# Token stage of a convolution, attention and experts kernel: another VectorE order at the drain of the first pass, a norm moved into the attention pass, the gate steps placed one expert earlier

## The chip, the cores and the metric

The kernel runs on the 8 cores of one Trainium2 chip. Every core works on one image of the batch of eight and nothing passes between cores. The metric is device microseconds of the slowest core; lower is better. Three runs of the kernel before took 1328.45, 1329.87 and 1331.12 us, median 1329.87 us.

## The reference

The whole is a deformable convolution block, then attention in which each of the 64 channels is a batch of its own, then a layer of eight experts with two of them taken per token. The change lies in the part from the second residual of the convolution block on:

```python
y = x + dcnv3(layer_norm(x, ln1_g, ln1_b), ...)
h = layer_norm(y, ln2_g, ln2_b)
h = gelu(h @ fc1_w.T + fc1_b)
x = y + (h @ fc2_w.T + fc2_b)            # u below, 3136 tokens x 64 channels a core
n = _ln_t(t)                             # norm "n"
Q = n @ Wq.T + bq; K = n @ Wk.T + bk; V = n @ Wv.T + bv
probs = softmax(einsum('bti,btj->btij', Q, K) / 8)
t = t + einsum('btij,btj->bti', probs, V)
xf = _ln_t(t)                            # norm "c"
probs = softmax(xf @ gate_w + gate_b); two largest of 8 kept per token
t = t + sum_e cw[:, e] * (gelu(xf @ W1[e] + b1[e]) @ W2[e] + b2[e])
```

So every token has its own 64x64 table of exponentials, and all eight experts are computed for every token, weighted by gates of which six are zero. All is float32.

## The kernel before, in words

Until about 979 us on the core shown a convolution stage runs (matmuls at L512), which the change does not touch. Then comes `token_stage`. No scheduler is at work in it: each engine has its own instruction list, written by loops, and runs it in order; semaphores with counts tie the lists together. PE is TensorE, DVE is VectorE, ACT is ScalarE, POOL is GpSimd; SP only issues DMAs.

The 3136 tokens lie in seven blocks: six of 512 tokens (4 columns of 128) and one of 64. The stage has three parts.

**First pass** (loop over t, L1374 on PE and L1744 on DVE). Block b passes in skewed steps through out projection, first residual (`first_sum`), norm "h", `fc1`, Gelu, `fc2`, second residual (`second_sum`), norm "n", transposes of the normed block (`n_transposes`, PE into the PSUM tile tr_n) and `nt_copy` (ACT) into nt, which the attention reads. A norm is five DVE instructions (`norm_first`, ending with the variance), a power on POOL (`rstd`) and a multiplication on DVE (`norm_second`, output tile xn). xn has two slots: "h" uses slot 0, "n" slot 1, so `norm_second("n", b)` waits until the transposes of block b-1 have read slot 1. tr_n is one bank, so `n_transposes(b)` waits for `nt_copy(b-1)`. When t is NTB+2, DVE does `prepare(0)` (the sign split of queries) and `first_diagonals` (four products qd of 128x512, which the first four units' scores read); only at the next t come norm n(5), second residual and norm of block 6.

**Attention pass** (loop over 49 units n of 64 tokens in groups q of four). Per unit: `scores(n)` (four 32-row matmuls into the four banks of s_ps), two exponentials on ACT, `sums(n)` into a_ps, `collect(n)` on DVE. The banks of s_ps lie over those of the first pass: row group r of s_ps uses tr_s, tr_h, tr_n and the first bank of fc_a for r = 0 to 3. Per group: `project(q+1)`, `prepare(q+1)`, the qd products on POOL (`diagonal`), `permute(q-1)` on PE and `attend(q-1)` on DVE. Near the end the expert layer is begun: `norm_first("c", 0)` at unit 42, `norm_second` at 43, `c_transposes(0)` at 45, `gate(0)` at 46, `gate_first(0)` on DVE at 47, `gate_second(0)` at 48. After the loop stand `collect(48)`, `attend(11)`, `attend(12)` and the norm of block 1, which feeds `c_transposes(1)`.

**Expert pass** (loop over blocks c, and in it over the eight experts e). `hidden(c, i)` multiplies experts 2i and 2i+1 with the normed block (fc_c), `hidden_gelu` on ACT writes he, `gated` on DVE multiplies he by the gates, and `expert(k)`, k = 8c+e, adds into the single bank moe_ps, with even e in its lower 64 columns of the array and odd e in the upper 64. PE issues `expert(k-3)` at step k. `expert(8c)` starts moe_ps anew with the rows of gt_f and waits for `moe_copy(c-1)` on ACT, which empties the bank. The gate steps of the next block run beside: `c_transposes(c+1)` (T_AT), `gate(c+1)` (L_AT), `gate_first` (nine DVE instructions), an exponential (`gate_exp`), `gate_second`, `gate_transposes(c+1)` (W_AT), `gate_copies`, a DMA to DRAM (g_dram) and from there, spread over 128 partitions, back into gates (four loads) and gt_f. Gelu and Exp need different tables of ACT, so each `gate_exp` has a table load before and one behind it. misc is one PSUM bank for the transposes and the gate logits. The helpers `mm` (L1196) and `A` (L1432) record most of PE's and ACT's instructions, so their lines stand for many steps, and tiles tell them apart.

Of the kernel before, what the change touches and what calls it, by code (L numbers as in the profile page):

```python
# [22 lines left out]
IMGS, H, W, C = 1, 56, 56, 64  # L23
# [147 lines left out]
def columns(b):  # L171

    return TILE_COLUMNS[b]
# [805 lines left out]
def token_stage(nc, d, samp_dram, g_dram, out, sem, tokens_in):  # L979
    with ExitStack() as ctx:  # L980
# [22 lines left out]
        xc = sb("xc2", [TP, 2, NT, C])  # L1003
        xsq = sb("xsq2", [TP, NT, C])
        stat = sb("stat2", [TP, 2, 4, NT])
        xn = sb("xn2", [TP, 2, NT, C])

        samp_t = sb("samp_t", [TP, 2 * TP])
        h_t = sb("h_t", [TP, 2 * TP])
# [85 lines left out]
        s_vs = sem("vst_ready")  # L1095
        s_pr = sem("prep_step")
        s_qd = sem("qd_ready")
        s_sc = sem("scores_filled")
        s_ex = sem("exp_done")
        s_r = sem("sums_filled")  # L1100
# [34 lines left out]
        PRS = 6  # L1135
        GATES = 8
        GWS = 4
        T_AT, L_AT, O_AT, W_AT = 0, 1, 4, 5
        T_UNIT, L_UNIT = NU - 4, NU - 3

        def mlp_out(b):
# [52 lines left out]
        def _(pe):  # L1194
# [34 lines left out]
            def n_transposes(b):  # L1229
                pe.wait_ge(s_xn, norm_number("n", b) + 1)  # L1230
                wait(pe, s_nt, b)
                transposes(tr_n, xn[:, 1], columns(b)).then_inc(s_tn, 1)

            def fc1(b):
                pe.wait_ge(s_thf, b + 1)
# [36 lines left out]
            def scores(n):  # L1272

                q, k = divmod(n, GU)
                if k == 0:
                    pe.wait_ge(s_ks, q + 1)
                    pe.wait_ge(s_qd, q + 1)
                if n == 0:
                    pe.wait_ge(s_nt, NTB)
                for r in range(4):  # L1280
                    if r % 2 == 0:
                        wait(pe, s_ex, 2 * (n - 1) + r // 2 + 1)
                    rows = slice(32 * r, 32 * (r + 1))
                    i = mm(s_ps[:, r, :], kst[rows, q % 2, k].rearrange("p h j -> p (h j)"), qd[rows, q % 2, k].rearrange("p t i -> p (t i)"))
                    if r % 2 == 1:
                        i.then_inc(s_sc, 1)
# [108 lines left out]
            for n in range(NU):  # L1395
                q, k = divmod(n, GU)
                scores(n)
                if k == 0 and q + 1 < NG:
                    project(q + 1)
                if n:  # L1400
                    sums(n - 1)
                if k == 2 and q >= 1:
                    permute(q - 1)
                if n == T_UNIT:
                    c_transposes(0)
                if n == L_UNIT:
                    gate(0)
            sums(NU - 1)
            permute(NG - 2)
            hidden(0, 0)  # L1410
            gate_transposes(0)
            permute(NG - 1)
            for c in range(NTB + 1):
                for e in range(E):
                    k = c * E + e
                    if 0 <= c < NTB and e % 2 == 0 and k:
                        hidden(c, e // 2)
                    if e == T_AT and c + 1 < NTB:
                        c_transposes(c + 1)
                    if e == L_AT and c + 1 < NTB:  # L1420
                        gate(c + 1)
                    if e == O_AT and c >= 1:
                        out_transposes(c - 1)
                    if e == W_AT and c + 1 < NTB:
                        gate_transposes(c + 1)
                    if 0 <= k - 3 < NTB * E:
                        expert(k - 3)

        @block.scalar
        def _(act):  # L1430
# [102 lines left out]
            for n in range(NU):  # L1533
                q, k = divmod(n, GU)
                exps(n, 0)
                exps(n, 1)
                if k == 0 and q + 1 < NG:
                    prepare(q + 1)
                if n == T_UNIT:
                    c_copy(0)  # L1540
                if n == L_UNIT + 1:
                    gate_exp(0)
            A(unread[:], half_power[:, 0:1], ACT.Gelu)
            gate_copies(0)
            for c in range(NTB + 1):
                for e in range(E):
                    if 0 <= c < NTB:
                        hidden_gelu(c * E + e)
                    if e == T_AT and c + 1 < NTB:
                        c_copy(c + 1)  # L1550
                    if e == 2 and c >= 1:
                        moe_copy(c - 1)
                    if e == 3 and c + 1 < NTB:
                        gate_exp(c + 1)
                    if e == W_AT and c + 1 < NTB:
                        gate_copies(c + 1)

        @block.vector
        def _(dve):
# [23 lines left out]
            def norm_second(kind, b):  # L1583
# [4 lines left out]
                if kind == "h":  # L1588
                    wait(dve, s_th, b)
                    slot_of = 0  # L1590
                elif kind == "n":
                    wait(dve, s_tn, b)
                    slot_of = 1
                else:
                    slot_of = b % 2
                    wait(dve, s_tc, b - 1)
                    if b < 2:
                        dve.wait_ge(s_tn, NTB)
# [32 lines left out]
            def first_diagonals():  # L1631

                dve.wait_ge(s_pr, PRS)
                for k in range(GU):
                    i = V.tensor_tensor(qd[:, 0, k], zq[:, k].unsqueeze(1).to_broadcast([TP, 8, C]),
                                        slot[:, 0].unsqueeze(2).to_broadcast([TP, 8, C]), ALU.mult)
                i.then_inc(s_qd, 1)

            def collect(n):
# [96 lines left out]
            for t in range(1, NTB + 5):  # L1736
# [8 lines left out]
                if t - 1 < NTB:  # L1745
                    norm_second("h", t - 1)
                if t - 4 == NTB - 1:
                    norm_second("n", NTB - 1)
                if t == 2:
                    zeros_and_ones()  # L1750
                if t == NTB + 2:
                    dve.wait_ge(s_late, LATE_CONSTS)
                    prepare(0)
                    first_diagonals()
            for n in range(NU):
                q, k = divmod(n, GU)
                if k == 1 and q + 1 < NG:
                    prepare(q + 1)
                if n == L_UNIT + 1:
                    gate_first(0)  # L1760
                if n == L_UNIT + 2:
                    gate_second(0)
                if n:
                    collect(n - 1)
# [3 lines left out]
                    norm_first("c", 0)  # L1768
                if n == T_UNIT - 2:
                    norm_second("c", 0)  # L1770
            collect(NU - 1)
            attend(NG - 2)
            attend(NG - 1)
            norm_first("c", 1)
            norm_second("c", 1)
            for c in range(NTB + 1):
                for e in range(E):
                    if e == 0 and 1 <= c + 2 < NTB:
                        if c + 2 >= NTB - 1:
                            dve.wait_ge(s_at, 3 * NG)  # L1780
                        norm_first("c", c + 2)
                    if e == 1 and 1 <= c + 2 < NTB:
                        norm_second("c", c + 2)
                    if e == 1 and c + 1 < NTB:
                        gate_first(c + 1)
                    if e == 3 and c + 1 < NTB:
                        gate_second(c + 1)
                    if e == 6 and c >= 1:
                        finish(c - 1)
# [4 lines left out]
        def _(pool):  # L1794
# [25 lines left out]
            for k, (kind, b) in enumerate(NORMS):  # L1820
# [2 lines left out]
                    for q in range(1, NG - 1):  # L1823
                        diagonal(q)
                rstd(k, columns(b))
                if (kind, b) == ("c", 0):
                    diagonal(NG - 1)
                if kind == "h":
                    bias_u(b)
# [71 lines left out]
```

## Time and profile before

| what | us |
|---|---|
| median of three runs | 1329.87 |
| the profiled execution's own time | 1331.78 |
| its span on core 5, the slowest | 1330.0 |
| spans of the eight cores | 1316.7 to 1330.0 |
| first matmul of the token stage | 979.34 |
| first scores | 1044.59 |
| expert(0) (first gt_f matmul) | 1225.38 |
| expert(8), expert(16) | 1242.99, 1258.61 |
| expert(40), expert(48) | 1304.59, 1319.39 |

All times in the text are microseconds from the start of the span on core 5. The profile's timeline merges equal neighbouring instructions of an engine into one row: start, length, engine, line, operation, what is written from what, shapes, and how many. In brackets stands the idle time of that engine ahead of the row and who ended it. A float32 matmul shows as two records, so "x8" is four matmuls. A releaser is inferred from semaphores; where several were waited for, the last one is named.

### The profile page before, as it was taken

Reading aid. Unit: us, or ns where it says so; the run is one execution under the profiler, and the core shown is the slowest. Engines: PE = TensorE matmul, PEld = TensorE weight load, DVE = VectorE, ACT = ScalarE, POOL = GpSimd, SP = SyncE. Lnnn points to the kernel's source line nnn. Section 1 sums busy time; section 2 is a strip of 40 time slices with the busy share of each in tenths; the row PEclk is TensorE's granted clock in tenths of the full one; section 3 lists DMA queues with packets and bytes.
Section 4 is the critical chain, followed back from the end, with each engine's and each line's share of the span. In section 5 each row is a group of like instructions: output and inputs, shape, how many; then the busy total and the mean of one; then the engine's idle time right before and its main releaser. Section 6 shows DMA issues by size and latency. Waiting matters only on the chain. (4 is left out here: it accounts for less than half of the span.)

```text
span 1330.0 us, 26005 instructions; the slowest of 8 cores (1316.7 to 1330.0 us)
## 1 busy us (share of the span) xinstructions
PE 1202.2 (90%) x9169; PEld 987.6 (74%) x9169; DVE 1135.7 (85%) x4090; ACT 1041.4 (78%) x1090; POOL 700.9 (53%) x867
## 2 busy tenths in 40 slices
PE   5798889899999899899999999999988799987997
PEld 2788888888888888898989898999976333323443
DVE  7699999999989998999999998999976587878663
ACT  3798898898897988899898888999933677764554
POOL 1899987777777764544555454555543132321000
PEclk9999999999999999999999999999977699997998
DMA  1888897798999999899989789899910000002444
GB/s 34 195 231 214 221 234 235 209 224 217 220 240 214 224 218 231 211 222 229 232 221 223 186 200 234 232 237 258 243 36 1 0 1 1 1 1 65 133 138 141
DMA packets 67995, 226.31 MB, mean 170 GB/s; under 512 B 24193, under 2 KB 26331, under 8 KB 67859
## 3 DMA queue, kind: packets, MB, share of 16 engines
q1 hardware_dynamic: 67864, 224.64, 67.1%
q8 instruction: 73, 1.20, 0.4%
q14 instruction: 58, 0.48, 0.1%
HBM read 221.09 MB, written 3.53 MB: 169 GB/s over the span
## 5 line engine op out<-in xcount | busy, mean ns | idle before, releaser
L512 PE MATMUL t_ps<-tab,hx 112*124 112x116 f32 (+1 forms) x7200 | 844.8, 277 | 64.6 <-DVE acc L840 48.6
L512 PEld LDWEIGHTS t_ps<-tab,hx 112*124 112x124 f32 (+1 forms) x7200 | 816.0, 191 | 101.6 <-DVE acc L840 80.0
L840 DVE CUSTOM_DVE_ANT_0 t_ps<-t_ps,hy 124x261 f32<-124x261 f32 (+1 forms) x1600 | 637.1, 460 | 61.0 <-PE t_ps L512 60.5
L621 ACT ACTIVATE ab<-ab,hat_bias 112x1488 f32<-112x1488 f32 (+1 forms) x336 | 461.3, 1407 | 50.4 <-DMA ab<-px_dram 49.0
L881 POOL TENSOR_TENSOR dy<-iota_y,py 128x522 f32<-128x522 f32 x224 | 221.2, 988 | 299.3 <-DVE hx L794 299.2
L840 DVE DVE_READ_ACCUMULATOR2_ANT acc<- 124x1 f32 (+1 forms) x1600 | 223.3, 140 | 0.0
L905 POOL TENSOR_TENSOR hy<-dy,mask 128x522 f32<-128x522 f32 x224 | 213.5, 974 | 6.0 <-ACT dy L615 4.1
L794 DVE TENSOR_SCALAR hx<-ab 112x1488 f32<-112x1488 f32 (+1 forms) x224 | 207.7, 927 | 8.5 <-ACT ab L621 8.4
L629 ACT ACTIVATE hx<-ab 112x1488 f32<-112x1488 f32 (+1 forms) x112 | 147.1, 1314 | 13.1 <-PE t_ps L512 13.0
L1432 ACT ACTIVATE e<-s_ps 128x1024 f32<-128x1024 f32 x98 | 95.1, 1023 | 39.0 <-PE s_ps L1196 39.0
L611 ACT ACTIVATE dy<-dy 128x1044 f32<-128x1044 f32 (+1 forms) x112 | 108.7, 970 | 12.4 <-POOL dy L881 12.1
L615 ACT ACTIVATE dy<-dy 128x1044 f32<-128x1044 f32 (+1 forms) x112 | 110.0, 983 | 3.6
L1812 POOL TENSOR_TENSOR qd<-zq,slot 128x512 f32<-128x512 f32 x45 | 45.5, 1042 | 108.5 <-DVE zq L1629 108.5
L1798 POOL TENSOR_TENSOR stat<-stat,half_power 128x4 f32<-128x4 f32 (+1 forms) x21 | 21.0, 1001 | 120.8 <-DVE stat L1581 120.8
L1196 PE MATMUL s_ps<-qd,kst 32*128 32x512 f32 x392 | 76.0, 673 | 6.5 <-POOL qd L1812 4.5
L933 POOL TENSOR_TENSOR x<-x,tap_product 64x224 f32<-64x224 f32 x96 | 67.0, 698 | 7.5
L1432 ACT ACTIVATE he<-fc_c,w_1b 128x512 f32<-128x512 f32 (+1 forms) x56 | 34.2, 640 | 39.9 <-PE fc_c L1196 39.8
L1718 DVE TENSOR_TENSOR he<-he,gates 128x512 f32<-128x512 f32 (+1 forms) x56 | 33.2, 630 | 37.0 <-ACT he L1432 21.3
L1196 PEld LDWEIGHTS s_ps<-qd,kst 32*128 32x128 f32 x392 | 23.3, 193 | 51.7 <-issue 27.7
L930 POOL TENSOR_TENSOR tap_product<-xpad,dw_taps 64x224 f32<-64x224 f32 x96 | 59.2, 617 | 4.0
L1643 DVE TENSOR_TENSOR y<-a_ps,slot 128x512 f32<-128x512 f32 x49 | 33.7, 687 | 29.0 <-PE a_ps L1196 29.0
L1196 PE MATMUL a_ps<-e,vst 128*32 128x512 f32 x392 | 54.3, 626 | 0.3 <-issue 0.3
(163 smaller groups left out, 904.0 us busy)
## 6 DMA issues: line engine op xcount, KB each, us to landing
ab<-px_dram SPq DMA_DIRECT2D x192, 651.0 KB, 7.3
ab<-px_dram SPq DMA_DIRECT2D x144, 504.0 KB, 6.6
gates<-g_dram SPq DMA_DIRECT2D x28, 512.0 KB, 7.3
px_dram<-px_raw SPq DMA_DIRECT2D x4, 279.0 KB
x_in<-in_x_dram SPq DMA_DIRECT2D x6, 128.0 KB, 8.6
s_in<-samp_dram SPq DMA_DIRECT2D x6, 128.0 KB, 9.1
out_dram<-o_sb SPq DMA_DIRECT2D x6, 128.0 KB, 7.6
px_dram<-px_raw SPq DMA_DIRECT2D x3, 216.0 KB
```

Of the source, the lines that this page charges most:

```text
L512: i = nc.tensor.matmul(t_ps[0:m, n % 2, p, 0:YC], hx[:, g % 2, first:first + m], tab[:, g * YC:(g + 1) * YC], start=True, stop=True)
L611: nc.scalar.activation(dy_of(u), dy_of(u), ACT.Abs).then_inc(s_da, 1)
L615: nc.scalar.activation(dy_of(u), dy_of(u), ACT.Relu, scale=-1.0, bias=1.0).then_inc(s_dr, 1)
L621: nc.scalar.activation(v, v, ACT.Abs, bias=hat_bias[:, 0:1]).then_inc(s_ab, 1)
L629: nc.scalar.activation(third(hx, u, 2), third(ab, u, 2), ACT.Relu, scale=-1.0, bias=1.0).then_inc(s_hxa, 1)
L794: V.tensor_scalar(third(hx, u, k), third(ab, u, k), 1.0, 0.0, ALU.subtract, ALU.min).then_inc(s_hx, 1)
L840: i = V.tensor_tensor_reduce(out=tv, in0=tv, in1=hy[0:m, g % 2, l], scale=1.0, scalar=0.0, op0=ALU.mult, op1=ALU.add, accum_out=acc[0:m, g ...
L881: i = Q.tensor_tensor(dy_of(u)[:, at], iota_y[0:LT, :].unsqueeze(1).unsqueeze(1).to_broadcast([LT, n, P, RY]), of_block(py, u)[:, at], ALU ...
L905: i = Q.tensor_tensor(hy[:, u % 2, at], dy_of(u)[:, at], of_block(mask, u)[:, at], ALU.mult)
L933: Q.tensor_tensor(dst, dst, over_tokens(vec[:, 2:3]) if k == 0 else product, ALU.add).then_inc(s_tap, 1)
L1196: return nc.tensor.matmul(dst, lhs, rhs, start=start, stop=stop, **kw)
L1432: return nc.scalar.activation(dst, src, f, **kw)
```

## The change

Seven edits, all in `token_stage`:

1. xn gets a third slot, and norm "n" alternates between slots 1 and 2 (`slot_of = 1 + b % 2`); `norm_second("n", b)` now waits for the transposes of block b-2 instead of b-1.
2. DVE's order at the drain: `prepare(0)` moves from behind norm n(5)'s first half to behind norm n(6)'s first half; then `norm_second("n", 6)`, then `first_diagonals`.
3. `scores(0)` waits for the first of the four qd products only (new semaphore s_qf), and its row groups 2 and 3 alone wait for the last `nt_copy` and the last Gelu; row groups 0 and 1 wait for the copies out of tr_s and tr_h.
4. The norm of block 1 moves into the attention pass: `norm_first("c", 1)` at unit 44, `norm_second("c", 1)` at 45. POOL makes its `rstd` ahead of `diagonal(12)`.
5. At the end of the attention pass: `gate_second(0)` moves from unit 48 to 47, `gate_transposes(0)` ahead of `sums(48)`, `hidden(0, 0)` ahead of `permute(11)`, `hidden(0, 1)` and `c_transposes(1)` ahead of the expert loop. ACT does `gate_copies(0)` ahead of the load of Gelu's table, then `hidden_gelu(0)` and `c_copy(1)`.
6. In the expert loop on PE: `c_transposes` goes two blocks ahead and to step 7, `gate` to step 0, `gate_transposes` to step 4.
7. On DVE `gate_first` goes to step 0, `gate_second` to step 2, the norm to steps 1 and 3; on ACT `gate_exp` to step 1, `gate_copies` to step 4, `c_copy` two blocks ahead to step 7.

```diff
-        xn = sb("xn2", [TP, 2, NT, C])
+        xn = sb("xn2", [TP, 3, NT, C])
...
-        T_AT, L_AT, O_AT, W_AT = 0, 1, 4, 5
+        T_AT, L_AT, O_AT, W_AT = 7, 0, 4, 4
...
-                transposes(tr_n, xn[:, 1], columns(b)).then_inc(s_tn, 1)
+                transposes(tr_n, xn[:, 1 + b % 2], columns(b)).then_inc(s_tn, 1)
...
                 if k == 0:
                     pe.wait_ge(s_ks, q + 1)
+                if n == 0:
+                    pe.wait_ge(s_tsf, NTB)
+                    pe.wait_ge(s_thf, NTB)
+                    pe.wait_ge(s_qf, 1)
+                elif k == 0 or n == 1:
                     pe.wait_ge(s_qd, q + 1)
-                if n == 0:
-                    pe.wait_ge(s_nt, NTB)
                 for r in range(4):
+                    if n == 0 and r == 2:
+                        pe.wait_ge(s_g1, 2 * NTB)
+                        pe.wait_ge(s_nt, NTB)
...
+            gate_transposes(0)
             sums(NU - 1)
+            hidden(0, 0)
             permute(NG - 2)
-            hidden(0, 0)
-            gate_transposes(0)
             permute(NG - 1)
+            hidden(0, 1)
+            c_transposes(1)
             for c in range(NTB + 1):
                 for e in range(E):
                     k = c * E + e
-                    if 0 <= c < NTB and e % 2 == 0 and k:
+                    if 0 <= c < NTB and e % 2 == 0 and k > 2:
                         hidden(c, e // 2)
-                    if e == T_AT and c + 1 < NTB:
-                        c_transposes(c + 1)
+                    if e == T_AT and c + 2 < NTB:
+                        c_transposes(c + 2)
...
+            gate_copies(0)
             A(unread[:], half_power[:, 0:1], ACT.Gelu)
-            gate_copies(0)
+            hidden_gelu(0)
+            c_copy(1)
...
-                    if 0 <= c < NTB:
+                    if 0 <= c < NTB and c * E + e:
                         hidden_gelu(c * E + e)
-                    if e == T_AT and c + 1 < NTB:
-                        c_copy(c + 1)
+                    if e == T_AT and c + 2 < NTB:
+                        c_copy(c + 2)
                     if e == 2 and c >= 1:
                         moe_copy(c - 1)
-                    if e == 3 and c + 1 < NTB:
+                    if e == 1 and c + 1 < NTB:
                         gate_exp(c + 1)
...
-                    wait(dve, s_tn, b)
-                    slot_of = 1
+                    wait(dve, s_tn, b - 1)
+                    slot_of = 1 + b % 2
...
+                    if k == 0:
+                        i.then_inc(s_qf, 1)
...
                 if t - 4 == NTB - 1:
+                    dve.wait_ge(s_late, LATE_CONSTS)
+                    prepare(0)
                     norm_second("n", NTB - 1)
+                    first_diagonals()
...
-                if t == NTB + 2:
-                    dve.wait_ge(s_late, LATE_CONSTS)
-                    prepare(0)
-                    first_diagonals()
...
                 if n == L_UNIT + 1:
                     gate_first(0)
-                if n == L_UNIT + 2:
                     gate_second(0)
...
+                if n == T_UNIT - 1:
+                    norm_first("c", 1)
+                if n == T_UNIT:
+                    norm_second("c", 1)
...
-            norm_first("c", 1)
-            norm_second("c", 1)
...
-                    if e == 0 and 1 <= c + 2 < NTB:
+                    if e == 1 and c + 2 < NTB:
...
-                    if e == 1 and 1 <= c + 2 < NTB:
+                    if e == 3 and c + 2 < NTB:
                         norm_second("c", c + 2)
-                    if e == 1 and c + 1 < NTB:
+                    if e == 0 and c + 1 < NTB:
                         gate_first(c + 1)
-                    if e == 3 and c + 1 < NTB:
+                    if e == 2 and c + 1 < NTB:
                         gate_second(c + 1)
...
-                if (kind, b) == ("c", 0):
+                if (kind, b) == ("c", 1):
                     diagonal(NG - 1)
```

How the lists move, at three places. DVE at the drain, before: the qd products (L1635) stand ahead of norm n(5)'s multiplication (L1599), of the second residual of block 6 (L1612) and of norm n(6).

```order
L1626 TENSOR_TENSOR m_b<-kq,k_cut 128x256
L1629 TENSOR_TENSOR zq<-m_a,m_b 128x256
L1635 TENSOR_TENSOR qd<-zq,slot 128x512 x4
L1599 TENSOR_TENSOR xn<-xc,stat 128x256
L1612 TENSOR_TENSOR u<-ub,tm 128x64
L1573 TENSOR_REDUCE stat<-u 128x1
L1575 SCALAR_TENSOR_TENSOR xc<-stat,u 128x64
L1577 TENSOR_TENSOR xsq<-xc 128x64
L1579 TENSOR_REDUCE stat<-xsq 128x1
L1581 TENSOR_SCALAR stat<-stat 128x1
L1599 TENSOR_TENSOR xn<-xc,stat 128x64
```

DVE at the drain, now (lines are 11 to 13 higher):

```order
L1592 TENSOR_SCALAR stat<-stat 128x1
L1631 TENSOR_REDUCE k_ext<-kq 128x4
L1632 TENSOR_REDUCE k_ext<-kq 128x4
L1634 TENSOR_SCALAR k_cut<-k_ext,split 128x8
L1636 TENSOR_TENSOR m_a<-kq,k_cut 128x256
L1637 TENSOR_TENSOR m_b<-kq,k_cut 128x256
L1640 TENSOR_TENSOR zq<-m_a,m_b 128x256
L1610 TENSOR_TENSOR xn<-xc,stat 128x64
L1646 TENSOR_TENSOR qd<-zq,slot 128x512 x4
```

All norms of the first pass now stand ahead of the qd products.

PE from the last sums (a_ps) to expert(0) (moe_ps), before; misc<-ident,g_w is gate_transposes, mix_ps is permute, misc<-ident,xn is c_transposes(1), misc<-w_gate is gate(1):

```order
L1196 MATMUL a_ps<-e,vst 32x512 x8
L1196 MATMUL mix_ps<-nd,ident 64x128 x4
L1196 MATMUL fc_c<-nt_c,w 128x256 x4
L1196 MATMUL misc<-ident,g_w 32x128
L1196 MATMUL mix_ps<-nd,ident 64x64 x2
L1196 MATMUL misc<-ident,xn 128x128 x2
L1196 MATMUL misc<-w_gate,nt_c 128x16 x2
L1196 MATMUL fc_c<-nt_c,w 128x256 x4
L1196 MATMUL moe_ps<-gt_f,w_2b 64x512
```

PE there, now:

```order
L1197 MATMUL a_ps<-e,vst 32x512 x4
L1197 MATMUL misc<-ident,g_w 32x128
L1197 MATMUL a_ps<-e,vst 32x512 x4
L1197 MATMUL fc_c<-nt_c,w 128x256 x4
L1197 MATMUL mix_ps<-nd,ident 64x128 x4
L1197 MATMUL mix_ps<-nd,ident 64x64 x2
L1197 MATMUL fc_c<-nt_c,w 128x256 x4
L1197 MATMUL misc<-ident,xn 128x128 x2
L1197 MATMUL misc<-w_gate,nt_c 128x16 x2
L1197 MATMUL moe_ps<-gt_f,w_2b 64x512
```

Both hidden steps now stand ahead of c_transposes(1) and gate(1), and permute(12) follows permute(11).

A block of the expert pass on PE from expert(8c) on, before:

```order
L1196 MATMUL moe_ps<-gt_f,w_2b 64x512
L1196 MATMUL moe_ps<-he,w 64x512
L1196 MATMUL fc_c<-nt_c,w 128x256 x4
L1196 MATMUL out_ps<-two_ident,mo 128x64 x4
L1196 MATMUL moe_ps<-he,w 64x512
L1196 MATMUL misc<-ident,g_w 32x128
L1196 MATMUL moe_ps<-he,w 64x512
L1196 MATMUL fc_c<-nt_c,w 128x256 x4
L1196 MATMUL moe_ps<-he,w 64x512 x2
L1196 MATMUL fc_c<-nt_c,w 128x256 x4
L1196 MATMUL misc<-ident,xn 128x128 x2
L1196 MATMUL moe_ps<-he,w 64x512
```

and now:

```order
L1197 MATMUL moe_ps<-gt_f,w_2b 64x512
L1197 MATMUL moe_ps<-he,w 64x512
L1197 MATMUL fc_c<-nt_c,w 128x256 x4
L1197 MATMUL out_ps<-two_ident,mo 128x64 x4
L1197 MATMUL misc<-ident,g_w 32x128
L1197 MATMUL moe_ps<-he,w 64x512 x2
L1197 MATMUL fc_c<-nt_c,w 128x256 x4
L1197 MATMUL moe_ps<-he,w 64x512
L1197 MATMUL misc<-ident,xn 128x128 x2
L1197 MATMUL moe_ps<-he,w 64x512
L1197 MATMUL fc_c<-nt_c,w 128x256 x4
L1197 MATMUL misc<-w_gate,nt_c 128x16 x2
```

Behind the last row shown stand experts 5 and 6 as one row "x2", where before experts 5, 6 and 7 stood apart. So experts 1 and 2 and experts 5 and 6 are neighbours now, and experts 3 and 4 no longer. On ACT the same stretch, around moe_copy (mo), before and now:

```order
L1432 ACTIVATE he<-fc_c,w_1b 128x512 x2
L1432 ACTIVATE mo<-moe_ps 128x512
L1432 ACTIVATE he<-fc_c,w_1b 128x512
L1432 ACT_TABLE_LOAD
L1432 ACTIVATE ge<-gl 128x32
```

```order
L1441 ACTIVATE he<-fc_c,w_1b 128x512 x2
L1441 ACT_TABLE_LOAD
L1441 ACTIVATE ge<-gl 128x32
L1441 ACT_TABLE_LOAD
L1441 ACTIVATE he<-fc_c,w_1b 128x512
L1441 ACTIVATE mo<-moe_ps 128x512
```

The gate's exponential with its two table loads stood behind moe_copy and stands ahead of it now.

## Rows read from the trace of the kernel before

**Rows 1.** Timeline, DVE, drain of the first pass (start, length, engine, line ...).

```profile
1030.99 0.42 DVE L1599 TENSOR_TENSOR xn<-xc,stat 128x256 f32<-128x256 f32 x1 [5.69 <-PE tr_n L1201]
...
1035.46 0.42 DVE L1620 TENSOR_REDUCE k_ext<-kq 128x4 f32<-128x256 f32 x1 [1.69 <-ACT kq L1432]
...
1037.82 2.50 DVE L1635 TENSOR_TENSOR qd<-zq,slot 128x512 f32<-128x512 f32 x4
```

**Rows 2.** Timeline, PE, drain.

```profile
1040.71 0.69 PE L1196 MATMUL tr_n<-ident,xn 128*64 128x128 f32 x2 [5.12 <-DVE xn L1599]
...
1043.38 0.66 PE L1196 MATMUL tr_n<-ident,xn 128*64 128x128 f32 x2 [1.20 <-ACT nt L1432]
1044.59 2.09 PE L1196 MATMUL s_ps<-qd,kst 32*128 32x512 f32 x8 [0.56 <-ACT nt L1432]
```

**Rows 3.** Timeline, ACT, drain.

```profile
1035.84 1.02 ACT L1432 ACTIVATE nt<-tr_n 64x1024 f32<-64x1024 f32 x1
1042.21 1.02 ACT L1432 ACTIVATE nt<-tr_n 64x1024 f32<-64x1024 f32 x1 [5.36 <-PE tr_n L1201]
1044.07 0.38 ACT L1432 ACTIVATE nt<-tr_n 64x256 f32<-64x256 f32 x1 [0.84 <-PE tr_n L1196]
```

**Rows 4.** Timeline, DVE, end of the attention pass.

```profile
1187.03 0.42 DVE L1573 TENSOR_REDUCE stat<-u 128x4 f32<-128x256 f32 x1
...
1189.12 0.68 DVE L1643 TENSOR_TENSOR y<-a_ps,slot 128x512 f32<-128x512 f32 x1
...
1201.23 0.69 DVE L1643 TENSOR_TENSOR y<-a_ps,slot 128x512 f32<-128x512 f32 x1 [1.08 <-PE a_ps L1196]
...
1202.90 0.18 DVE L1672 TENSOR_TENSOR gr<-misc,b_gate 128x32 f32<-128x32 f32 x1
...
1205.82 0.68 DVE L1643 TENSOR_TENSOR y<-a_ps,slot 128x512 f32<-128x512 f32 x1
```

**Rows 5.** Timeline, PE, from the attention pass to expert(8).

```profile
1211.81 1.12 PE L1196 MATMUL mix_ps<-nd,ident 128*64 128x128 f32 x8 [2.96 <-DVE nd L1647]
...
1215.43 0.69 PE L1196 MATMUL mix_ps<-nd,ident 128*64 128x64 f32 x4
1220.71 1.22 PE L1196 MATMUL misc<-ident,xn 128*128 128x128 f32 x4 [4.59 <-DVE xn L1599]
...
1223.37 2.08 PE L1196 MATMUL fc_c<-nt_c,w 64*128 64x256 f32 x8
1225.38 1.96 PE L1196 MATMUL moe_ps<-gt_f,w_2b 8*64 8x512 f32 x2
```

**Rows 6.** Window of 2 us: busy PE, PEld, DVE, ACT, POOL; granted clock, DMA, GB/s.

```profile
1230.00:1232.00 2.00, 2.00 (x8) 0.73 (x6) 0.26 (x1) 0.70 (x2) 0.00 (x0) 0.56 0.00 0
```

**Rows 7.** Timeline, PE, expert(8) to expert(16).

```profile
1242.99 1.04 PE L1196 MATMUL moe_ps<-gt_f,w_2b 8*64 8x512 f32 x2 [0.73 <-issue]
...
1250.47 1.08 PE L1196 MATMUL moe_ps<-he,w 128*64 128x512 f32 x4
...
1254.18 0.62 PE L1196 MATMUL misc<-w_gate,nt_c 128*128 128x16 f32 x4
1254.73 1.07 PE L1196 MATMUL moe_ps<-he,w 128*64 128x512 f32 x2
```

**Rows 8.** Timeline, ACT, around moe_copy(0).

```profile
1242.30 0.60 ACT L1432 ACTIVATE mo<-moe_ps 128x512 f32<-128x512 f32 x1 [0.30 <-PE moe_ps L1196]
...
1243.49 1.28 ACT L1432 ACT_TABLE_LOAD   x1
...
1245.03 1.28 ACT L1432 ACT_TABLE_LOAD   x1
1246.33 1.27 ACT L1432 ACTIVATE he<-fc_c,w_1b 128x512 f32<-128x512 f32 x2
```

**Rows 9.** Timeline, PE, last full block.

```profile
1309.66 0.41 PE L1196 MATMUL misc<-ident,g_w 128*32 128x128 f32 x2
...
1319.39 0.40 PE L1196 MATMUL moe_ps<-gt_f,w_2b 8*64 8x128 f32 x2 [2.96 <-DMA gt_f<-g_dram]
```

More of the change, by code:

```diff
@@ L1097, in token_stage @@
         s_qd = sem("qd_ready")
+        s_qf = sem("first_unit_qd_ready")
         s_sc = sem("scores_filled")
```

## The prediction

> **What bounds the kernel now.** I read the page first: the token stage takes the last 350 us of the 1330.0 us span, and no engine is full there. So I went to the chain that ended last and then, for three places, to the timeline of each engine, looking for the wait that ends last. The windows gave the granted clock.
>
> At the drain the waiting is circular. PE idles 5.12 us for norm n(5)'s result, then 1.20 and 0.56 us for copies by ACT, until the first scores at 1044.59 [rows 2]. DVE makes that result late twice: it waits 5.69 us for PE to empty the one slot of xn, and then does 2.50 us of qd products ahead of the norm [rows 1]. From the attention pass to the experts, PE waits 2.96 us for `collect(47)` and 4.59 us for block 1's norm, and its clock is low until 1231.8 (granted 0.56 in 1230 to 1232, that is 1.2 GHz for 1.76 of the 2 us and 2.4 GHz after) [rows 5, 6]. Inside the expert pass PE is the bound: from `expert(8)` at 1242.99 to `expert(16)` is 15.6 us, with one idle piece of 0.73 us, the wait for `moe_copy` to empty the only bank [rows 7]. In the last block 2.96 us of idle time wait for the load of gt_f [rows 9].
>
> **The drain (edits 1 to 3).** With the third slot norm n(5) no longer waits for PE, and it is ahead of `prepare(0)`. It needs no more than the power on POOL after its own first half, and is done before PE asks. `nt_copy(4)` ends at 1035.84 + 1.02 = 1036.86 as before, as ACT is busy until 1035.84 [rows 3]. From there the chain is PE and ACT in turn, priced by the same rows: wait 0.15, transposes of block 5 1.47 (1040.71 to the copy at 1042.21 less 0.03), copy 1.02, wait 0.15, transpose of block 6 0.66, so it ends at 1036.86 + 0.15 + 1.47 + 0.03 + 1.02 + 0.15 + 0.66 = 1040.3 [rows 2, 3]. The other entry is DVE: `prepare(0)` from 1035.7 (norm n(6)'s first half now stands ahead; keys are there at 1035.46), 2.36 long (1035.46 to 1037.82), the last norm 0.2, the first of four qd products 0.62: 1038.9 [rows 1]. That is earlier, so it is hidden. `scores(0)` starts at 1040.3, and its groups 2 and 3 after the last copy (0.38) and two waits at 1040.9, against 1044.59 [rows 2, 3]. PE's next step needs all four groups, so I count **-3.7 us**. Bounds: -4.3 if what matters is the first half, and -2.0 if the clock rises at the old time instead of as many us after the first scores, as ten us of scores would then run longer at half rate. I take -3.7 since the exponentials and `project(1)` hang on both halves.
>
> **The hand-over (edits 4, 5).** `norm_first("c", 1)` costs DVE 2.1 us (1187.03 to 1189.12 for block 0) and the multiplication 0.4, between collects; 1.1 us of this fits in a wait at 1201.23 and 0.4 in another [rows 4]. The rest delays `collect(47)`, so `permute(11)` starts 0.7 to 1.0 us later than 1211.81. The norm of block 0 at unit 42 stays, and the qd product of the last group has room. `gate_transposes(0)` (0.41 at the high clock [rows 9]) no longer stands between the permutes, so `permute(12)` starts at about 1215.7 against 1215.43 [rows 5]. Now the 4.59 us wait goes, but what is late next is the gate: `hidden(0,1)`, `c_transposes(1)` and `gate(1)` follow on PE, then `gate_first(1)` on DVE, which now stands ahead of `gated(0)`, and `expert(0)` waits for that. In numbers: 1215.7 + 0.7 for the permute + 2.0 for hidden + 2.66 from c_transposes to the end of gate (1220.71 to 1223.37) + 2.92 for `gate_first` (1202.90 to 1205.82) + 0.7 for a 128x512 product + 0.1 = 1224.8, against 1225.38 [rows 4, 5]: **-0.6 us**. At the high clock the three PE steps are half as long and it would be -2.9; 0 is the other bound. The earlier loads of gates for block 0 buy nothing, as no row waits for them.
>
> **Block 0, expert(0) to expert(8).** It took 17.6 us (1225.38 to 1242.99) with the clock low for the first 6.4 [rows 5 to 7]. The clock rose 11.1 us after PE took up work at 1220.71 [rows 5, 6]. Now PE idles 3.6 us (`gate_first` and `gated`) right ahead of `expert(0)`, so I expect the rise 8 to 10 us after it: some 2.6 us more at half rate, +1.3, and +0.1 for the steady effect below. **+1.4 us**, bounds -3.0 (no low clock at all) and +2.3.
>
> **The steady blocks (edits 6, 7).** Two neighbouring experts, one in each half of the array, take 1.08 us together ("x4" [rows 7]), where one alone takes 1.07. The new order makes two such pairs and breaks one: -1.0 us of PE work per block. But `gate_exp` with its two table loads now stands ahead of `moe_copy` on ACT. From the start of `hidden(c,0)` ACT needs 1.2 until the first Gelu, 1.27 for two, 1.54 for load and exponential (1243.49 to 1245.03), 1.30 for the other load, 0.6 for a third Gelu and 0.60 for the copy, so the bank is free at 6.5 [rows 8]. PE in that time does hidden 1.04 (2.08 at half the clock, halved), gate 0.55 (1254.18 to 1254.73), the pair 1.0, hidden 1.04, expert 1.0: 4.63 [rows 5, 7]. The wait grows from 0.73 to 6.5 - 4.63, about 1.85. Per block that is -1.0 + 1.1 = +0.1. Four intervals up to `expert(40)` make +0.4, and I add 0.4 as the fifth block's PE work is shorter (its last norm block is one column) and ACT's is not: **+0.8 us**. Bounds: -4.0 if the copy is never late, +1.6 with 0.2 more per block.
>
> First the row: on ACT the Gelu starts 1.30 us after the start of the load before it, 0.02 after its end [rows 8]. The Trainium skill, "ScalarE: Activation LUTs", section "What ACT_TABLE_LOAD costs", gives about 1283 ns for the load and about 1380 ns more of draining for every switch. By the row the ACT chain is 6.5 us; by the page, as an estimate, 2.8 us longer. The 1.28 agrees with the trace, the rest does not show in it.
>
> **The last block.** `gate_exp` is absent there, so the pair is a plain gain of 1.0. The gate transposes come one expert sooner, but PE's work behind them shrinks not at all, so `expert(48)` still comes 9.7 us after them and waits for gt_f as before (1309.66 to 1319.39 [rows 9]). **-1.0 us**, bounds 0 and -1.5. The tail behind is unchanged.
>
> **Sum.** -3.7 - 0.6 + 1.4 + 0.8 - 1.0 = -3.1 us. The profiled execution took 1331.78, 1.91 above the median shown, and would take 1328.7; from the median, **1326.8 us**.
>
> **Rivals.**
> *The pairs pay* (0.10): ACT is early enough, and the five waits ahead of `expert(8)` to `expert(40)` stay at 0.73. For it: PE is the bound in rows 7. Against: the order of one list, which nothing can overtake. 5 x 1.1 less: 1321.3 us.
> *The clock stays high, or comes back sooner, at the hand-over* (0.12). For it: the idle time is in smaller pieces than 2.96 and 4.59. Against: idle time in all is much the same. `expert(0)` 2.3 and block 0 some 2 us earlier: 1322.5 us.
> *The drain's gain is lost to the clock* (0.16): it rises as late as before in both places, -3.7 becomes -2.0 and +1.4 becomes +2.3. 1329.4 us, no change that can be measured.
> *Slower: ACT's list ahead of `moe_copy` is longer than the rows make it* (0.05), for instance as `gate_exp` waits for `gate_first`, which has about 0.1 us in hand. Each us there costs five. From 1.15 us a block on (5 x 1.15 = 5.8 = 3.1 + 2.7) the whole is slower by over 0.2%; at 1.5 us it is 1334.3. Against: the 1.54 and 1.30 in rows 8.
> By the skill's page above, the same place would cost 2.8 us a block, an estimated 1340.8 us; the rows speak against it.
>
> **How the numbers follow.** My forecast has 0.57, with a range of its own from 1325.0 to 1328.6 by its bounds; 0.6 of it lies more than 0.2% (2.7 us, about what a measurement of this kernel tells from no change) below 1329.87. Faster: 0.57 x 0.6 + 0.10 + 0.12 = 0.56. Slower: 0.05. Same: the rest, 0.39. The range holds the forecast, the lost gain and most of the high clock: 1322.5 to 1329.6 us.
>
> **What would show it.** The first scores come 3.7 to 4.3 us sooner after the stage's first matmul than the 65.3 us of before (979.34 to 1044.59), on every core by about as much, with the 5.12 us wait gone. `permute(12)` near where it was relative to the scores, and `expert(0)` waiting some 3 us for DVE. Blocks 8 to 16 at 15.6 to 15.8 us, with "x4" rows twice a block and about 1.8 us of idle time ahead of gt_f, released by mo. I am wrong if that idle time stays below 1.2 (then faster) or passes 3 us (then slower), if the clock rises within 6 us of `expert(0)`, or if the first scores move by less than 3 us.

## The result and the profile after

The changed kernel takes 1340.1 us (median of four runs, 1339.32 to 1341.18) against 1329.49 us for the kernel before: the ratio is 1.0078, interval 1.0064 to 1.0092. It is slower by 10.6 us where 3.1 us less were forecast, and outside the range.

The profiled execution's span is 1338.7 us on core 1, the slowest. The cores begin the stage up to 7 us apart, so the table takes means over the eight cores of the profiled executions. Each stretch ends with the first matmul of the step named.

| stretch | before, us | after, us | measured | forecast |
|---|---|---|---|---|
| start of the span to the stage's first matmul (not touched) | 976.80 | 977.53 | +0.7 | 0 |
| to the first scores | 62.66 | 58.51 | -4.1 | -3.7 |
| to expert(0) | 180.50 | 180.20 | -0.3 | -0.6 |
| to expert(8) | 17.70 | 18.09 | +0.4 | +1.4 |
| to expert(40), four blocks | 61.58 | 72.89 | +11.3 | +0.8 |
| to expert(48), the last full block | 13.09 | 15.01 | +1.9 | -1.0 |
| to the end | 9.31 | 9.44 | +0.1 | 0 |

Four of the six steps from the first matmul on are within about 1 us of the forecast; the loss is in the steady blocks and the last full one. The first rows show the steady blocks on PE (timeline, core 1; columns as in [rows 7]):

```profile
1239.71 1.04 PE L1197 MATMUL moe_ps<-gt_f,w_2b 8*64 8x512 f32 x2 [1.82 <-issue]
...
1244.11 1.08 PE L1197 MATMUL moe_ps<-he,w 128*64 128x512 f32 x4
...
1250.44 1.08 PE L1197 MATMUL moe_ps<-he,w 128*64 128x512 f32 x4
...
1252.52 1.07 PE L1197 MATMUL moe_ps<-he,w 128*64 128x512 f32 x2
1255.41 1.11 PE L1197 MATMUL moe_ps<-gt_f,w_2b 8*64 8x512 f32 x2 [1.82 <-issue]
1256.45 1.97 PE L1197 MATMUL moe_ps<-he,w 128*64 128x512 f32 x2
...
1272.71 1.34 PE L1197 MATMUL moe_ps<-gt_f,w_2b 8*64 8x512 f32 x2 [1.82 <-issue]
...
1275.88 2.08 PE L1197 MATMUL fc_c<-nt_c,w 64*128 64x256 f32 x8
...
1280.35 1.98 PE L1197 MATMUL moe_ps<-he,w 128*64 128x512 f32 x4
...
1293.16 1.32 PE L1197 MATMUL moe_ps<-gt_f,w_2b 8*64 8x512 f32 x2 [1.82 <-issue]
```

Block 1 is the forecast to the tenth: two pairs ("x4" of 1.08 us), a wait of 1.82 us where 0.73 stood, and 15.70 us from expert(8) to expert(16) against 15.61. But behind the wait that ends at 1255.41 an expert takes 1.97 us and not 1.07, and a pair 1.98; the blocks behind take 17.3 and 20.45 us. The same instructions at twice the length mean the lower clock, and the windows of 2 us on core 1 say so (columns as in [rows 6]):

```profile
1254.00:1256.00 2.00, 0.59 (x2) 0.19 (x2) 1.86 (x7) 1.88 (x4) 0.00 (x0) 1.00 0.47 174
1256.00:1258.00 2.00, 2.00 (x4) 0.29 (x2) 1.90 (x10) 0.00 (x0) 1.39 (x1) 0.56 0.00 0
...
1271.00:1273.00 2.00, 0.29 (x1) 0.19 (x2) 1.90 (x5) 1.99 (x4) 0.00 (x0) 1.00 1.05 377
1273.00:1275.00 2.00, 2.00 (x4) 0.29 (x2) 1.86 (x11) 0.19 (x1) 1.39 (x1) 0.58 0.16 64
...
1277.00:1279.00 2.00, 2.00 (x11) 1.35 (x8) 0.28 (x1) 0.69 (x1) 0.00 (x0) 0.50 0.00 0
...
1283.00:1285.00 2.00, 2.00 (x11) 0.76 (x7) 0.22 (x1) 0.94 (x2) 0.00 (x0) 0.86 0.56 127
```

Read the clock, the column behind the five busy times. It stands at 1.00 in the window in which PE idles, and falls behind it, when PE is fully busy again (0.56, then 0.50, that is 1.2 GHz); it comes back only near 1283.6. PE is busy for all 2.00 us of a window at 0.50, so its busy share alone hides the loss. On the eight cores, 33 of the 40 waits ahead of expert(8) to expert(40), 1.82 to 2.24 us each, are followed by a fall within 2.5 us. Before the change none of the 40 waits there, 0.73 or 0.74 each, is. The clock is low for 23.9 to 44.4 us between expert(8) and expert(48), on the mean of the cores 31.6 us, where before it was never low.

The Trainium skill, "TensorE: Matmul & The Clock Gate", section "A second HAM failure mode: psum-queue depth-cycling", tells of a bf16 kernel that cycles through PSUM banks in each iteration: PE idles shortly between its groups of matmuls, so often that the clock swings between its two levels. This trace agrees in the short idle times, 1.82 us each, and in the swings; here the matmuls are float32 and the wait is for a single bank.

What makes the wait is ACT's list, as forecast (timeline, ACT, core 1):

```profile
1251.30 1.28 ACT L1441 ACT_TABLE_LOAD   x1
1252.59 0.23 ACT L1441 ACTIVATE ge<-gl 128x32 f32<-128x32 f32 x1
1252.84 1.28 ACT L1441 ACT_TABLE_LOAD   x1
1254.13 0.69 ACT L1441 ACTIVATE he<-fc_c,w_1b 128x512 f32<-128x512 f32 x1
1254.72 0.59 ACT L1441 ACTIVATE mo<-moe_ps 128x512 f32<-128x512 f32 x1
```

PE is done with the bank at 1253.59 (1252.52 + 1.07). The copy starts 1.13 us later, with no idle time of ACT ahead of it; before, it stood ahead of the loads [rows 8].

The two places in front of the expert pass came out nearly as read. At the drain (timeline, PE, core 1) the 5.12 us wait of [rows 2] is gone. The first half of the scores follows the last transposes at once; the half that needs the last copy starts 0.63 us behind it, inside the last row shown. The table takes the first half: on the mean of the cores it comes 4.1 us sooner, where the prediction had 4.3 for it, and the second half 3.5, where it had 3.7:

```profile
1037.36 0.66 PE L1197 MATMUL tr_n<-ident,xn 128*64 128x128 f32 x2 [1.41 <-ACT nt L1441]
...
1039.99 0.66 PE L1197 MATMUL tr_n<-ident,xn 128*64 128x128 f32 x2 [1.20 <-ACT nt L1441]
1040.58 2.71 PE L1197 MATMUL s_ps<-qd,kst 32*128 32x512 f32 x8
```

At the hand-over (timeline, PE, then DVE, core 1) the 4.59 us wait of [rows 5] for the norm is replaced by one for gated(0), which stands behind the nine instructions of gate_first(1):

```profile
1212.54 0.66 PE L1197 MATMUL mix_ps<-nd,ident 128*64 128x64 f32 x4 [2.55 <-issue]
...
1216.83 1.03 PE L1197 MATMUL misc<-w_gate,nt_c 128*128 128x16 f32 x4 [0.47 <-ACT nt_c L1441]
1221.57 1.96 PE L1197 MATMUL moe_ps<-gt_f,w_2b 8*64 8x512 f32 x2 [3.70 <-DVE he L1731]
```

```profile
1217.90 0.19 DVE L1685 TENSOR_TENSOR gr<-misc,b_gate 128x32 f32<-128x32 f32 x1 [3.62 <-PE misc L1197]
...
1220.83 0.68 DVE L1731 TENSOR_TENSOR he<-he,gates 128x512 f32<-128x512 f32 x1
```

### The profile page after: what moved, and what is told of

Same layout as the page of the kernel before. It is cut to its first block and busy times, and to the rows that moved or that the text cites. A ratio compares the mean times of both kernels' runs of the same rounds, so it can differ in the third digit from the quotient of the medians.

```text
span 1338.7 us, 26007 instructions; the slowest of 8 cores (1322.8 to 1338.7 us)
## 1 busy us (share of the span) xinstructions
PE 1210.2 (90%) x9169; PEld 993.3 (74%) x9169; DVE 1136.7 (85%) x4090; ACT 1038.9 (78%) x1090; POOL 701.4 (52%) x867
## 5 line engine op out<-in xcount | busy, mean ns | idle before, releaser
L611 ACT ACTIVATE dy<-dy 128x1044 f32<-128x1044 f32 (+1 forms) x112 | 108.5, 969 | 17.3 <-POOL dy L881 17.3
```

Source lines behind the costliest of these rows:

```text
L611: nc.scalar.activation(dy_of(u), dy_of(u), ACT.Abs).then_inc(s_da, 1)
```

## The experiments

Three theories of the low clock: WAIT, the longer idle piece ahead of expert(8c) lets it fall; PAIRS, two experts in the array at once do; HAND-OVER, the new start of the pass does. Ratios are to the kernel before, run on the same chip (1330.34 us for the first four; 1330.6 us for the others, which ran on another chip).

**1. A second bank for moe_ps.** The change, with odd blocks in the bank that stood unused:

```diff
+        moe_b = (moe_ps, unused_ps)
...
-                    wait(pe, s_mo, c)
+                    wait(pe, s_mo, c - 1)
...
-                    mm(moe_ps[0:C, 0:n], w_2b[:], gt_f[:, c % 2, 0:n], True, False)
+                    mm(moe_b[c % 2][0:C, 0:n], w_2b[:], gt_f[:, c % 2, 0:n], True, False)
...
-                i = mm(moe_ps[cols, 0:n], w_2[:, e, :], src, e == 1, e >= E - 2)
+                i = mm(moe_b[c % 2][cols, 0:n], w_2[:, e, :], src, e == 1, e >= E - 2)
...
-                A(mo[:, 0:n], moe_ps[:, 0:n], ACT.Copy).then_inc(s_mo, 1)
+                A(mo[:, 0:n], moe_b[c % 2][:, 0:n], ACT.Copy).then_inc(s_mo, 1)
```

> The change with a second bank for moe_ps (odd blocks use the bank that stood unused), so that expert(8c) waits for moe_copy(c-2) and not for moe_copy(c-1). Three theories of the low clock in the steady blocks. WAIT: the one idle piece of 1.82 us ahead of expert(8c) lets the clock fall. With it gone the granted clock stays at 2.4 GHz from block 1 to the last block, a block takes about 14.5 us (15.7 less most of the wait), and the time is 1340.1 - 10.5 (expert(16) to expert(40) 56.8 down to 46.3) - 2 (last block) - 5 x 1.2 = about 1321.5 us. PAIRS: two experts in the array at once let it fall; they are still there, so the clock falls in every block and the time is 1332 us or more. HAND-OVER: the start of the pass (edits 4, 5) brings on the falling; also 1332 us or more.

1317.5 us, ratio 0.9907 (0.9885 to 0.9929). Timeline of PE and a window on core 3:

```profile
1248.04 1.07 PE L1198 MATMUL unused_ps<-he,w 128*64 128x512 f32 x2
1249.74 1.07 PE L1198 MATMUL moe_ps<-gt_f,w_2b 8*64 8x512 f32 x2 [0.63 <-DVE he L1732]
...
1264.29 1.07 PE L1198 MATMUL unused_ps<-gt_f,w_2b 8*64 8x512 f32 x2 [0.64 <-DVE he L1732]
```

```profile
1250.00:1264.00 14.00, 13.66 (x68) 6.06 (x66) 10.43 (x31) 8.45 (x14) 1.39 (x1) 1.00 0.39 100
```

Blocks take 14.55 us at a clock of 1.00, pairs and hand-over unchanged. From expert(8) to expert(40) no core has the low clock; behind expert(40) three have it for 3.4 to 6.8 us, the three on which PE waits 1.01, 1.19 and 1.42 us ahead of it. WAIT stands, the others fall. What is left is a wait of 0.63 us for gated(8c), which DVE does behind gate_first(c+1). The time is 4 us below what was expected; 1.1 us of it is the fifth block (see run 2), and the rest was not taken apart.

**2. The wait filled.** The change, with a matmul that nobody reads:

```diff
                 pe.wait_ge(s_hg, k + 1)
+                if e == 0 and c >= 1:
+                    mm(unused_ps[:], ident[:], e_sb[:, 0, 0, :])
                 if e == 0:
```

> The change with one more matmul ahead of expert(8c) in blocks 1 to 6, 128x512 from finished exponentials into the unused bank, read by nobody, about 1.0 us. The wait for moe_copy stays where it is in time, but PE works through 1.0 of its 1.82 us. WAIT: about 0.8 us of idle time is left as before the change (0.73), the clock stays at 2.4 GHz, a block takes 15.7 us, and the time is 1340.1 - 10.5 - 2 = about 1327.5 us, near the 1326.8 forecast for the change. PAIRS and HAND-OVER: the clock falls as without the extra matmul, 1338 to 1341 us.

1325.68 us, ratio 0.9970 (0.9953 to 0.9988). On PE (timeline, core 1):

```profile
1264.37 1.07 PE L1197 MATMUL moe_ps<-he,w 128*64 128x512 f32 x2
1266.08 1.13 PE L1197 MATMUL unused_ps<-e,ident 128*128 128x512 f32 x2 [0.64 <-DVE he L1733]
1267.21 1.07 PE L1197 MATMUL moe_ps<-gt_f,w_2b 8*64 8x512 f32 x2
```

The wait for moe_copy is as long as before this edit and blocks take 15.68 us, but PE idles 0.64 us of it only, and the clock stays high (0 to 2.1 us low up to expert(48)). This is nearly the kernel that the prediction reckoned with: from expert(8) to expert(48) the mean is 74.4 us against 74.7 before the change, -0.3 where +0.8 - 1.0 = -0.2 were forecast. That the sums agree is in part luck: up to expert(40) it is -0.2 and not +0.8, from there -0.1 and not -1.0. In the fifth block, whose transposes are those of the one-column block, experts 3 and 4 overlap as a third pair. Without a wait it takes 11.99 us (five cores of run 1) against 14.75 - 0.73 = 14.02 before, 2.0 less and not 1.0. In the last block three cores wait 1.8 to 1.95 us for gated(48), and the added matmul is longer than the wait that it fills.

**3. The wait alone, in the kernel before.** No pairs, no new hand-over, only a longer list of ACT ahead of moe_copy; what the added copy writes is not read:

```diff
                     if e == 2 and c >= 1:
+                        act.wait_ge(s_r, NU)
+                        A(e_sb[:, 0, 0:3, :], e_sb[:, 1, 0:3, :], ACT.Copy)
                         moe_copy(c - 1)
```

> The kernel before, unchanged but for one more ACT copy of 128x1536 (some 1.4 us, its result is not read) ahead of each moe_copy, so that the wait ahead of expert(8c) grows from 0.73 to about 1.8 us with no new pairs and the old hand-over. At 2.4 GHz each of the six blocks takes 1.1 us more. WAIT: the clock falls in the steady blocks as in the changed kernel, 1329.5 + 6.6 + 8 to 12 = 1344 to 1348 us. PAIRS and HAND-OVER: the clock stays high, blocks take 16.7 us, 1329.5 + 6.6 = about 1336 us.

1345.1 us, ratio 1.0116 (1.0094 to 1.0139). Timeline of PE and windows on core 7:

```profile
1242.49 1.04 PE L1196 MATMUL moe_ps<-gt_f,w_2b 8*64 8x512 f32 x2 [1.69 <-issue]
1262.23 1.04 PE L1196 MATMUL moe_ps<-gt_f,w_2b 8*64 8x512 f32 x2 [1.69 <-issue]
```

```profile
1241.00:1243.00 2.00, 0.51 (x2) 0.19 (x2) 1.90 (x6) 1.98 (x4) 0.00 (x0) 1.00 0.09 35
1243.00:1245.00 2.00, 2.00 (x8) 0.67 (x8) 0.87 (x4) 1.97 (x3) 0.00 (x0) 0.93 0.00 0
1245.00:1247.00 2.00, 2.00 (x12) 1.27 (x8) 1.17 (x6) 1.45 (x3) 0.00 (x0) 0.50 0.00 0
```

The clock falls here too, for 10.2 to 27.3 us of a core's way from expert(8) to expert(48). Up to expert(32), a block without a fall takes 16.57 us, one with it 18.2 to 21.3. So the wait does it with no pair and in the old order. It doesn't do it each time: 22 of the 40 waits of 1.69 us ahead of expert(8) to expert(40) are followed by a fall within 2.5 us, the other 18 are not.

**4. Edits 6 and 7 undone.** The gate steps of the loop back at their places, on PE, ACT and DVE (PE's and one of DVE's lines shown):

```diff
-        T_AT, L_AT, O_AT, W_AT = 7, 0, 4, 4
+        T_AT, L_AT, O_AT, W_AT = 0, 1, 4, 5
...
-                    if e == T_AT and c + 2 < NTB:
-                        c_transposes(c + 2)
+                    if e == T_AT and 1 <= c and c + 1 < NTB:
+                        c_transposes(c + 1)
...
-                    if e == 0 and c + 1 < NTB:
+                    if e == 1 and c + 1 < NTB:
                         gate_first(c + 1)
```

> The change without edits 6 and 7: drain and hand-over as changed, the gate steps of the expert loop on PE, ACT and DVE at their places of before (c_transposes(1) stays ahead of the loop). WAIT and PAIRS: the clock stays high, blocks take 15.6 us with 0.73 us of waiting, and what is left is the drain's gain (4.1 us on the mean of the cores), the hand-over's 0.3 and block 0's loss of 0.4: about 1325.5 us. HAND-OVER: the clock falls in the steady blocks here too, 1335 us or more.

1324.18 us, ratio 0.9940 (0.9923 to 0.9958). Blocks are back at 15.61 us and the clock is high, so HAND-OVER falls by itself. It also brought what was not expected: the first scores to expert(0) take 176.8 us and not 180.2. Ahead of expert(0) only DVE's list differs: gate_first(1) stands behind gated(0) again, and the first half of block 2's norm ahead of it. Run 7 takes the move of gate_first(1) alone.

**5. ACT's order alone.** The change, with gate_exp behind moe_copy from block 1 on:

```diff
-                    if e == 1 and c + 1 < NTB:
+                    if e == (1 if c == 0 else 2) and c + 1 < NTB:
                         gate_exp(c + 1)
```

> The change with one step of ACT's list moved: from block 2's gate on, gate_exp with its two table loads stands behind moe_copy again (at e = 2 instead of e = 1). ACT LIST: the 1.82 us wait is the time that gate_exp and the loads put ahead of moe_copy; it shrinks to the 0.7 of before or less, a block takes 14.6 to 14.9 us, the clock stays at 2.4 GHz, and the time is within 2 us of the 1317.5 us of the kernel with the second bank. OTHER: something else ends the wait (a load of gates, a DVE step); it stays at 1.8 us, the clock falls, and the time is 1338 us or more.

1321.09 us, ratio 0.9939 (0.9922 to 0.9957), 3.6 us above run 1 (on the other chip) where 2 were allowed. On PE and ACT (timelines, core 5):

```profile
1268.96 1.04 PE L1197 MATMUL moe_ps<-gt_f,w_2b 8*64 8x512 f32 x2 [0.73 <-DVE he L1731]
```

```profile
1268.26 0.60 ACT L1441 ACTIVATE mo<-moe_ps 128x512 f32<-128x512 f32 x1 [0.30 <-PE moe_ps L1197]
1268.88 1.28 ACT L1441 ACT_TABLE_LOAD   x1
```

ACT now waits 0.30 us for PE ahead of the copy, the wait is 0.73 us again, the three blocks up to expert(32) take 14.62 us each on every core, and the clock stays high up to expert(40). One line moved in one list is worth the loss of the steady blocks and the pairs' gain on top. Of the 3.6 us, 0.9 lie between expert(8) and expert(48) (14.62 against 14.55 three times, 12.9 against 12.5, 12.4 against 12.2). In the profiled execution the cores also begin the stage 3.1 us later on the mean (980.0 against 977.0), which no edit touches; whether that holds for the other runs is open.

**6. The second bank in the kernel before** (the diff of run 1, on the kernel before).

> The kernel before with a second bank for moe_ps and nothing else. BANK WAIT: the 0.73 us ahead of each expert(8c) is the wait for moe_copy, as the prediction read it, and goes: blocks of 14.9 us instead of 15.6, 6 x 0.7 = 4 us less than before, about 1326 us. RING: the block's length in the kernel before is set by a ring through the gate steps, DVE and ACT, and the 0.73 turns up as another wait: blocks stay at 15.6 us and the time at that of the kernel before within 0.2%.

1327.59 us, ratio 0.9981 (0.9970 to 0.9993). On every core expert(8) to expert(16) takes 14.84 us, 0.77 less than 15.61, and PE's timeline shows no idle time ahead of expert(16). So the 0.73 us was the wait for moe_copy, as the prediction read it. Some 2.5 of the 4 us arrive (0.0019 x 1330.6), and in the later blocks the gain is lost in part: DVE then waits for the loads of gates, 4.77 us on core 0 ahead of gated(40) (timeline, DVE), and expert(48) comes 13.8 us after expert(40) instead of 13.1.

```profile
1298.21 0.69 DVE L1719 TENSOR_TENSOR he<-he,gates 128x512 f32<-128x512 f32 x1 [4.77 <-DMA gates<-g_dram]
```

**7. gate_first(1) behind gated(0)** (run 1, and this line):

```diff
-                    if e == 0 and c + 1 < NTB:
+                    if e == (1 if c == 0 else 0) and c + 1 < NTB:
                         gate_first(c + 1)
```

> The change with the second bank, and in block 0 gate_first(1) on DVE behind gated(0) again instead of ahead of it. GATE AHEAD: gate_first(1) is what expert(0) waits for; without it the stretch from the first scores to expert(0) falls from 180.4 us (mean of the cores) to 176.8, as in the run without edits 6 and 7, block 0 gives back some 2 us since its gate chain now starts later, and the time is 1 to 2 us under 1317.5. OTHER: expert(0) waits for something else (c_transposes(1), the permute, a load); the stretch stays at 180 us.

1315.24 us, ratio 0.9893 (0.9875 to 0.9910). PE goes from the gate to expert(0) with no wait (timeline, core 5):

```profile
1211.95 1.03 PE L1198 MATMUL misc<-w_gate,nt_c 128*128 128x16 f32 x4 [0.47 <-ACT nt_c L1442]
1212.91 1.97 PE L1198 MATMUL moe_ps<-gt_f,w_2b 8*64 8x512 f32 x2
```

The stretch to expert(0) falls from 180.4 to 176.4 us: GATE AHEAD holds. Block 0 gives nothing back (16.8 against 16.7, 2 us had been expected), but the last blocks do: 1.3 us more from expert(32) to expert(48) and 0.8 in the tail. On core 5 PE then waits for he, and DVE for a load of gates (timelines):

```profile
1287.06 1.08 PE L1198 MATMUL unused_ps<-gt_f,w_2b 8*64 8x512 f32 x2 [1.77 <-DVE he L1732]
```

```profile
1286.31 1.29 DVE L1732 TENSOR_TENSOR he<-he,gates 128x512 f32<-128x512 f32 x2 [2.13 <-DMA gates<-g_dram]
```

This is the lowest median of all, though its interval overlaps that of run 1, which ran on the other chip.

**8. Edits 1 to 3 alone, in the kernel before.** Their diff is the part of the change on xn, s_qf and the drain.

> The kernel before with edits 1 to 3 alone. DRAIN: the first scores come 4 us sooner after the stage's first matmul (mean of the cores 58.5 instead of 62.7), nothing behind them changes, and the time is 4 us under that of the kernel before. CLOCK: the stretches behind give it back as the clock rises as late as before, and the time is within 0.2% of the kernel before.

1326.56 us, ratio 0.9974 (0.9964 to 0.9983). The first scores come after 59.05 us instead of 62.66, 3.6 less, and 3.5 us of it arrive in the time (0.0026 x 1330.6). One thing came in that nobody expected. On core 1 a single wait of 1.34 us, for a late gated(24), is followed by 6.8 us of low clock, in a kernel whose other waits up to expert(40) are 0.73 (timeline of PE and windows, core 1):

```profile
1266.54 1.07 PE L1197 MATMUL moe_ps<-gt_f,w_2b 8*64 8x512 f32 x2 [1.34 <-DVE he L1727]
```

```profile
1264.70:1268.70 4.00, 2.66 (x8) 0.54 (x8) 2.74 (x9) 2.39 (x4) 0.00 (x0) 0.99 1.03 375
1268.70:1275.30 6.60, 6.60 (x21) 3.55 (x22) 5.17 (x16) 3.34 (x6) 0.00 (x0) 0.50 0.06 25
```

## Why the prediction was wrong

**The step that failed** is the one on the steady blocks: "The wait grows from 0.73 to 6.5 - 4.63, about 1.85. Per block that is -1.0 + 1.1 = +0.1." For a block of full size the sum is right (1.82 us of wait, 15.70 us for block 1, on the seven cores whose clock was still high), and so are both of its parts: the pairs save their microsecond and gate_exp's table loads make the copy late. What was wrong is what stands behind it unsaid: that a microsecond more of idle time costs a microsecond. The wait was priced as time only. It also took the clock, in 33 of 40 places, and 31.6 us at half rate do the work of 15.8 us; against run 2, from expert(8) to expert(48), that is 87.9 us and not 74.4. Runs 1, 2 and 5 shorten or fill the wait in three ways (a bank, work, an order) and the clock stays high up to expert(40) in each; run 3 puts the wait alone into the kernel before and it falls. PAIRS and HAND-OVER are out by the same runs. What stays open is why some waits of one length are followed by a fall and others are not (7 of 40 here, 18 of 40 in run 3).

**No rival had it.** The slower one named the right list, but asked for 1.15 us a block more than the forecast's 1.85, a wait of some 3 us; the wait was 1.82, and the loss came by a mechanism that it didn't have. The estimate of 1340.8 us for table loads that cost 2.8 us more a block lies near the measured 1340.1 by luck: the two loads and the exponential between them take 2.83 us in all (1251.30 to 1254.13), as the rows of before had them. The clock was weighed at the drain and the hand-over only, where it was already low in the trace. But the trace did hold a warning: the 2.96 us wait of [rows 9] on core 5 was followed 1.1 us later by a fall, in the last block, where little work was left for it to cost (windows, core 5; columns as in [rows 6]):

```profile
1318.00:1320.00 2.00, 0.61 (x4) 0.38 (x4) 0.49 (x2) 0.00 (x0) 0.00 (x0) 1.00 0.99 399
...
1321.00:1323.00 2.00, 2.00 (x10) 1.88 (x12) 0.62 (x3) 0.60 (x2) 0.00 (x0) 0.50 0.57 221
```

The warning is not a clear one: the clock falls in that block on every core, 1.6 us behind a wait of 2.43 us on core 1, 3.2 to 7.1 us behind one of 0.73 to 0.94 on the six others.

**The rest, by its steps.** The drain was forecast at -4.3 for the first half of the scores and -3.7 for the second, and gave -4.1 and -3.5 in the change, -3.6 and -3.0 alone. The rival that the clock takes its gain is out: the clock rises 10.0 us behind the first scores, 9.6 before the change (means of the cores), so it rises sooner as well, and run 8 keeps 3.5 us (2.3 to 4.8) where that rival leaves 2.0. The hand-over was forecast at -0.6 and gave -0.3, for the reason given: gate_first(1) is what is late next (3.70 us of wait for DVE). It was read as a fixed price, and run 7 shows that it was the order of two DVE steps, worth 4.0 us of that stretch. Block 0 was forecast at +1.4 and gave +0.4: on core 1 the clock rose 7.3 us after expert(0) (at 1228.9) and not 8 to 10. The +0.8 missed the third pair of the fifth block, which is worth 1.0 more (run 2). The last block's -1.0 was lost to the clock as well (+1.9). It does stand at the high clock of run 5, where PE has the same list: on the six cores where PE idles no more than 0.75 us ahead of expert(48), expert(40) to expert(48) takes 11.6 us, against 12.58 on five cores before.

## What to carry to other kernels

Where PE is the bound and its clock is high, price a new wait on it twice: as time, and as what it can do to the clock of the work behind it. A step that makes PE's work shorter and the wait longer by the same amount is not neutral. Before an order is changed, look in the trace for waits that left the clock high and for waits with a fall behind them (0.73 us in 40 places and 2.96 us on core 5 in the kernel before), and don't take a forecast wait between the two for harmless: up to expert(40) falls stand behind waits from 1.01 us on (core 1 in run 1), and some waits of 1.82 us have none. A second PSUM bank, or a short piece of work put into the wait, is cheap cover.

## What the hardware showed

The clock fell in a pass where PE has little idle time: PE was busy 13.9 of the 15.7 us of block 1, and the blocks behind it lost the clock again and again, as each brings its own wait of 1.82 us. The fall comes when PE is already busy again, up to 2.5 us behind the end of the wait, so it looks at first as if the work itself had caused it. And it can be filled away: one matmul of 1.13 us into a bank that nobody reads made the kernel 14.4 us faster (1340.1 to 1325.68).
